# Eight-core attention and gated feed-forward kernel: new instruction orders on all five engines, new bank turns, and a TensorE that leaves its branch later

### What is the reference?

```python
# attention block; x is 16 x 512 x 128, 16 heads of 8
xn = _rms(x, g1)
Q, K, V = (einsum('bsf,ef->bse', xn, W).reshape(b, s_len, H, HD) for W in (Wq, Wk, Wv))
Q1, Q2 = split(elu(Q), 2); K1, K2 = split(elu(K), 2)
kv1 = einsum('bshe,bshd->bsed', K1, V) * SCALE      # per token, over its own heads
kv2 = einsum('bshe,bshd->bsed', K2, V) * SCALE
attn = einsum('bshe,bsed->bshd', Q1, kv1) - lmb * einsum('bshe,bsed->bshd', Q2, kv2)
attn = (1.0 - LAMBDA_INIT) * _rms(attn, g2)
attn = attn.reshape(b, s_len, E)
attn = _rms(attn, g3) + attn
out = einsum('bsf,ef->bse', gelu(einsum('bse,fe->bsf', attn, W1)), W2) + attn
# feed-forward block
h = silu(tlin(x, w1)) * tlin(x, w2)                 # 128 -> 512
h = gelu(tlin(h, h1))                               # 512 -> 512
h = gelu(tlin(h, h2))                               # 512 -> 512
ffn = tlin(h, w3)                                   # 512 -> 128
# the whole
x = x + _layernorm(attention(_layernorm(x)))
x = x + _layernorm(feed_forward(_layernorm(x)))
```

### What was edited?

Every engine's order of steps is rewritten, and `BANK_USES` with it. GpSimd makes two products fewer (the kv product of tile 1 and the w product of tile 3 go to VectorE), and some steps change engine: the reorder of k, the copy of `x_t` 1 and the token squares of pairs 0 to 2 go to ScalarE; `copy_kv_t` 2 goes to ScalarE and `copy_kv_t` 1 to VectorE. `mlp_down` 0 and 1, `w_transposes` 7 and `head_sums` 3 move ahead of the branch. TensorE waits at the end of its branch for the last output tile to be written in SBUF. Cut to the parts up to the feed-forward part, and TensorE's end:

```diff
-    KV_PRODUCTS_ON_POOL = (1, 3, 5, 7)
-    W_PRODUCTS_ON_POOL = (3, 5, 7)
+    KV_PRODUCTS_ON_POOL = (3, 5, 7)
+    W_PRODUCTS_ON_POOL = (5, 7)
...
     IDLE_MATMULS = {
-        ("x_t", 0): 14, ("qk", 0): 3, ("qk", 1): 4, ("kv_t", 0): 1, ("attn", 0): 2, ("token", 2): 5,
-        ("token", 3): 2, ("xn2_t", 0): 4, ("f1", 0, 0): 4,
+        ("x_t", 0): 14, ("qk", 0): 2, ("v", 1): 4, ("kv_t", 0): 3, ("kv", 0): 1, ("token", 3): 10,
+        ("f1", 0, 0): 4,
...
-            constants(); masks(); scales(); rstd("in", 0); rstd("in", 1); rstd("in", 2); kv_products(1); scale_w3()
-            kv_products(3); rstd("in", 3); centre_w23(); kv_products(5); w_products(3); kv_products(7)
-            w_products(5); w_products(7); rstd("attn", 0); token_squares(2); rstd("attn", 1); rstd("mid", 0)
-            tokens(2); rstd("mid", 1); normalise_mid(1); rstd("attn", 2); low("gate", 0, 0); low("gate", 0, 1)
-            low("gate", 0, 2); rstd("attn", 3); rstd("mid", 2); low("gate", 0, 3); low("gate", 1, 0)
-            low("gate", 1, 1); low("h1", 0, 0); low("h1", 0, 1); low("gate", 1, 2); low("gate", 1, 3)
-            rstd("mid", 3); low("h1", 1, 0); low("h1", 1, 2); low("h1", 1, 3); low("gate", 2, 1); low("gate", 2, 2)
-            rstd("ffn", 0); low("gate", 3, 1); rstd("ffn", 1); low("gate", 3, 2); low("h1", 2, 1); low("h1", 2, 3)
-            low("h1", 3, 0); low("h1", 3, 2); rstd("ffn", 2)
+            constants(); masks(); scales(); rstd("in", 0); rstd("in", 1); scale_w3(); rstd("in", 2); kv_products(3)
+            rstd("in", 3); centre_w23(); kv_products(5); kv_products(7); w_products(5); w_products(7)
+            rstd("attn", 0); rstd("attn", 1); rstd("mid", 0); rstd("mid", 1); token_gain(2); low("gate", 0, 0)
+            rstd("attn", 2); low("gate", 0, 1); low("gate", 0, 2); rstd("attn", 3); low("gate", 0, 3)
+            low("gate", 1, 0); low("gate", 1, 2); rstd("mid", 2); rstd("mid", 3); low("h1", 1, 2); low("h1", 1, 1)
+            rstd("ffn", 0); low("gate", 2, 0); low("gate", 2, 1); low("gate", 2, 2); low("gate", 3, 0)
+            low("gate", 2, 3); low("gate", 3, 2); rstd("ffn", 1); rstd("ffn", 2)
...
-            load_table(EXP_AND_LN); reorder("v"); copy_x_t(0); relu(0); exp(0); v_copy(1); relu(1); exp(1); v_copy(3)
-            copy_x_t(2); lambda_exp(); copy_kv_t(0); rests(0); v_copy(5); relu(2); exp(2); copy_kv_t(1); rests(1)
-            copy_x_t(3); kv_copy(3); squares(0); relu(3); v_copy(7); exp(3); rests(2); head_ln(0); head_exp(0)
-            squares(1); kv_copy(5); head_ln(1); head_exp(1); token_ln(0); copy_kv_t(3); token_exp(0); kv_copy(7)
-            token_ln(1); token_exp(1); load_table(GELU_AND_TANH); squares(2); mlp_gelu(0); mlp_gelu(1); load_table(EXP_AND_LN)
-            head_ln(2); block_squares(0); squares(3); head_exp(2); block_squares(1); head_ln(3); head_exp(3)
-            mid_squares(0); token_ln(2); token_exp(2); mid_squares(1); token_ln(3); token_exp(3)
-            load_table(GELU_AND_TANH); mlp_gelu(2); tanh(0, 0); tanh(0, 1); tanh(0, 2); block_squares(2); tanh(0, 3)
...
+            load_table(EXP_AND_LN); reorder("k"); reorder("v"); copy_x_t(0); relu(0); lambda_exp(); exp(0); copy_x_t(1)
+            v_copy(3); relu(1); exp(1); rests(0); copy_kv_t(0); copy_x_t(2); v_copy(5); relu(2); rests(1); exp(2)
+            copy_x_t(3); rests(2); squares(0); v_copy(7); relu(3); exp(3); head_ln(0); head_exp(0); squares(1)
+            token_squares(0); copy_kv_t(2); head_ln(1); head_exp(1); kv_copy(5); token_squares(1); token_ln(0)
+            token_exp(0); copy_kv_t(3); token_ln(1); token_exp(1); load_table(GELU_AND_TANH); kv_copy(7); squares(2)
+            mlp_gelu(0); mlp_gelu(1); load_table(EXP_AND_LN); block_squares(0); head_ln(2); head_exp(2); squares(3)
+            token_squares(2); block_squares(1); head_ln(3); mid_squares(0); head_exp(3); token_ln(2)
...
-            stats_in(0); reorder("k"); reorder("q"); scale_in(0); stats_in(1); gain_columns(); scale_in(1)
-            stats_in(2); copy_x_t(1); elu(0); kv_products(0); scale_in(2); stats_in(3); lambda_products(); elu(1)
-            kv_products(2); lambda_fold(); w23_sums(); w_products(0); scale_in(3); w_products(1); elu(2)
-            kv_products(4); w_products(2); elu(3); kv_products(6); copy_kv_t(2); heads(0); token_squares(0)
-            w_products(4); heads(1); token_squares(1); token_gain(0); tokens(0); w_products(6); token_gain(1)
-            tokens(1); flag(); heads(2); block_residual(0); heads(3); token_squares(3); block_residual(1)
-            token_gain(2); normalise_mid(0); xn2_high(0); token_gain(3); xn2_low(0); tokens(3); silu(0, 0)
-            silu(0, 1); silu(0, 2); gate(0, 0); high("gate", 0, 0); gate(0, 1); gate(0, 2); xn2_low(1)
...
+            stats_in(0); reorder("q"); scale_in(0); stats_in(1); scale_in(1); lambda_products(); gain_columns()
+            lambda_fold(); elu(0); stats_in(2); kv_products(0); kv_products(1); scale_in(2); elu(1); stats_in(3)
+            kv_products(2); w_products(0); w_products(1); scale_in(3); copy_kv_t(1); w23_sums(); elu(2)
+            w_products(2); w_products(3); kv_products(4); elu(3); heads(0); kv_products(6); heads(1); w_products(4)
+            flag(); token_gain(0); tokens(0); token_gain(1); tokens(1); w_products(6); heads(2); block_residual(0)
+            block_residual(1); heads(3); token_squares(3); normalise_mid(0); xn2_high(0); xn2_low(0)
+            normalise_mid(1); tokens(2); token_gain(3); tokens(3); silu(0, 0); xn2_high(1); gate(0, 0); xn2_low(1)
...
-            transpose_x(0); qk(0); v(0); transpose_x(1); qk(1); v(1); kv_transposes(0); transpose_x(2)
-            kv_transposes(1); qk(2); v(2); kv_transposes(2); kv_fold(0); kv_transposes(3); w_transposes(0)
-            kv_fold(1); transpose_x(3); w_transposes(1); qk(3); v(3); kv_transposes(4); w_transposes(2)
-            kv_transposes(5); head_sums(0); w_transposes(3); kv_fold(2); kv_transposes(6); head_sums(1)
-            token_sums(0); kv_transposes(7); w_transposes(4); kv_fold(3); token_sums(1); w_transposes(5); mlp_up(0)
-            total_rests(); w_transposes(6); mlp_up(1); head_sums(2)
...
+            transpose_x(0); qk(0); v(0); transpose_x(1); v(1); qk(1); kv_transposes(0); kv_transposes(1)
+            transpose_x(2); kv_fold(0); v(2); qk(2); kv_transposes(2); kv_transposes(3); w_transposes(0)
+            transpose_x(3); kv_fold(1); w_transposes(1); v(3); qk(3); w_transposes(2); head_sums(0)
+            w_transposes(3); kv_transposes(4); kv_transposes(5); head_sums(1); kv_transposes(6); kv_fold(2)
+            token_sums(0); kv_transposes(7); token_sums(1); total_rests(); w_transposes(4); kv_fold(3)
+            w_transposes(5); mlp_up(0); mlp_up(1); head_sums(2); mlp_down(0); w_transposes(6); w_transposes(7)
...
-                mlp_down(0); w_transposes(7); mlp_down(1); head_sums(3); token_sums(2); token_sums(3)
-                transpose_xn2(0); mlp_up(2); up("f1", 0, 0, exact); up("f1", 0, 1, exact); up("f1", 0, 2, exact)
-                mlp_down(2); up("f1", 0, 3, exact); up("f2", 0, 0, exact); mlp_up(3); up("f2", 0, 1, exact)
...
+                token_sums(2); token_sums(3); transpose_xn2(0); up("f1", 0, 0, exact); up("f1", 0, 1, exact)
+                up("f1", 0, 2, exact); up("f1", 0, 3, exact); mlp_up(2); transpose_xn2(1); up("f2", 0, 0, exact)
+                up("f2", 0, 1, exact); mlp_up(3); up("f2", 0, 2, exact); mlp_down(2); up("f1", 1, 0, exact)
+                up("f1", 1, 1, exact); mlp_down(3); hidden("h1", 0, 0, 0, 1, exact); up("f1", 1, 2, exact)
...
+                hidden("h2", 3, 2, 2, 4, exact); down(6, 0, 1); hidden("h2", 3, 3, 1, 4, exact); down(4, 0, 4)
+                down(5, 0, 4); down(6, 1, 4); down(7, 0, 4)
+
+                pe.wait_ge(out_ready, PAIRS + 1)
```

More of the change, by code:

```diff
@@ L39, in layer_program @@
     BANK_USES = [
-        [("x_t", 0), ("qk", 2), ("attn", 1), ("mlp", 1), ("token", 3), ("f2", 0, 0), ("block", 3), ("y", 0),
[15 rows of a table removed]
-        [("x_t", 2), ("attn", 0), ("token", 1), ("block", 0), ("f1", 0, 1), ("xn2_t", 1), ("f2", 1, 0),
-         ("f1", 1, 3), ("h1", 1, 1), ("h2", 1, 1), ("f1", 3, 2), ("f2", 3, 2), ("h1", 3, 1), ("h2", 3, 1)]]
+        [("x_t", 0), ("kv", 0), ("qk", 3), ("token", 0), ("mlp", 1), ("token", 2), ("mlp", 2), ("f2", 0, 2),
[16 rows of a table added]
     IDLE_MATMULS = {
-        ("x_t", 0): 14, ("qk", 0): 3, ("qk", 1): 4, ("kv_t", 0): 1, ("attn", 0): 2, ("token", 2): 5,
-        ("token", 3): 2, ("xn2_t", 0): 4, ("f1", 0, 0): 4,
+        ("x_t", 0): 14, ("qk", 0): 2, ("v", 1): 4, ("kv_t", 0): 3, ("kv", 0): 1, ("token", 3): 10,
+        ("f1", 0, 0): 4,
     }
@@ L657, in _ @@
-            token_ln(1); token_exp(1); load_table(GELU_AND_TANH); squares(2); mlp_gelu(0); mlp_gelu(1); load_table(EXP_AND_LN)
-            head_ln(2); block_squares(0); squares(3); head_exp(2); block_squares(1); head_ln(3); head_exp(3)
-            mid_squares(0); token_ln(2); token_exp(2); mid_squares(1); token_ln(3); token_exp(3)
```

(49 more changed lines are left out.)

93 lines of the change are left out of this document (45 added, 48 removed), and 31 rows, old and new, of the table BANK_USES.

### What did one profiled run look like?

The page is one execution under the profiler, slowest core; times in us unless marked ns, Lnnn a source line. Parts: engine busy times, 40 slices in busy tenths (PEclk is TensorE's granted clock), DMA queues, the critical chain, the costliest instruction groups (busy, mean ns, idle before and its releaser), DMA issues.

```text
span 104.7 us, 2051 instructions; the slowest of 8 cores (102.7 to 104.7 us)
## 1 busy us (share of the span) xinstructions
PE 92.4 (88%) x716; PEld 87.0 (83%) x716; DVE 67.0 (64%) x155; ACT 63.5 (61%) x174; POOL 52.7 (50%) x84
## 2 busy tenths in 40 slices
PE   3999969899986998989999999999999999999500
PEld 3998858789965967979999988999999999999400
DVE  0445999998859760495898994826798819600400
ACT  1404528496853689899897725759853329549700
POOL 6842876819972330779399492650056607500300
PEclk9999999999999999999999999999999999999996
DMA  2968999993000000000000000000000110000030
GB/s 53 161 126 299 336 206 332 400 424 147 6 6 0 0 3 6 0 0 0 6 0 0 0 0 0 6 0 0 0 0 6 53 50 0 3 6 0 6 105 2
DMA packets 4173, 7.20 MB, mean 69 GB/s; under 512 B 448, under 2 KB 2624, under 8 KB 3904
## 3 DMA queue, kind: packets, MB, share of 16 engines
q1 hardware_dynamic: 3728, 6.76, 20.4%
q10 hardware_dynamic: 432, 0.27, 1.2%
HBM read 3.88 MB, written 0.52 MB: 42 GB/s over the span
## 4 chain that ended last, share of the span: by engine, by line
PE 58%; DVE 18%; DMA 7%; ACT 6%; issue 4%; SPq 1%; DVEq 0%; ACTq 0%
PE ps L991 12%; PE ps L993 11%; PE ps L865 10%; DMA rows_sb<-in_rows 7%; PE ps L972 6%; PE ps L1006 6%; DVE xn L735 2%; PE ps L952 2%; PE ps L942 2%; DVE root_t L342 2%; PE ps L953 2%; DVE h_act_lo L375 2%; DVE xn L361 1%; PE ps L906 1%; PE ps L853 1%
## 5 line engine op out<-in xcount | busy, mean ns | idle before, releaser
L647 ACT ACTIVATE h_act<-ps,columns_sb 128x256 f32<-128x256 f32 x32 | 13.2, 474 | 9.0 <-PE ps L993 9.0
L865 PE MATMUL ps<-ident,prods 128*128 128x128 f32 x128 | 16.4, 275 | 0.2
L991 PE MATMUL ps<-h_act_hi,h_hi 128*128 128x256 f32 x64 | 16.2, 288 | 0.3
L991 PE MATMUL ps<-gate_act_hi,h_hi 128*128 128x256 f32 x64 | 16.2, 287 | 0.0
L993 PE MATMUL ps<-h_act_lo,h_hi 128*128 128x256 f32 x64 | 15.7, 279 | 0.0
L993 PE MATMUL ps<-gate_act_lo,h_hi 128*128 128x256 f32 x64 | 15.7, 279 | 0.0
L865 PEld LDWEIGHTS ps<-ident,prods 128*128 128x128 f32 x128 | 14.3, 142 | 1.3 <-DVE prods L336 0.4
L853 PE MATMUL ps<-ident 128*128 128x128 f32 x78 | 13.1, 327 | 1.6 <-POOL ident L408 1.6
L853 PEld LDWEIGHTS ps<-ident 128*128 128x128 f32 x78 | 12.5, 241 | 1.8 <-POOL ident L408 1.6
L375 POOL TENSOR_TENSOR gate_act_lo<-gate_act,gate_act_hi 128x256 fp32r<-128x256 f32 x12 | 8.8, 749 | 8.8 <-ACT gate_act_hi L506 8.6
L991 PEld LDWEIGHTS ps<-h_act_hi,h_hi 128*128 128x128 f32 x64 | 12.0, 188 | 0.8 <-DVE h_act_lo L375 0.7
(11 more groups left out here) (122 smaller groups left out, 206.5 us busy)
## 6 DMA issues: line engine op xcount, KB each, us to landing
h_full<-in_h_t SPq DMA_DIRECT2D x2, 1024.0 KB, 14.2
h_hi<-h_full SPq DMA_DIRECT2D x2, 1024.0 KB, 6.9
f_full<-in_f_t SPq DMA_DIRECT2D x1, 512.0 KB, 9.6
f_hi<-f_full SPq DMA_DIRECT2D x1, 512.0 KB, 8.3
out<-x SPq DMA_DIRECT2D x3, 128.0 KB, 1.9
w_sb<-in_w SPq DMA_DIRECT2D x1, 320.0 KB, 8.7
xs<-in_x SPq DMA_DIRECT2D x2, 128.0 KB, 4.9
xs<-in_x ACTq DMA_DIRECT2D x2, 128.0 KB, 5.8
```

The source lines that it names most:

```text
L647: nc.scalar.activation(act_full[name][:, p % 2, j, :], bank(name, p, j)[:, 0:PTOK], ACT.Gelu, scale=scale[:, j:j + 1]).then_inc(full_ready ...
L865: last = nc.tensor.matmul(to, source[:, b * PT:(b + 1) * PT], ident[:, :], is_transpose=True, start=(b == 0), stop=(b == blocks - 1))
L991: nc.tensor.matmul(to, w_hi[what][:, w_at], act_hi[source][:, p % 2, k, :], start=(k == 0), stop=False)
```

### How fast was the old version?

| | before |
|---|---|
| runs, us | 106.38, 106.40, 114.32; median 106.40 |
| profiled execution, us | 106.54 |
| its span, slowest core (core 2), us | 104.7 |
| spans of the eight cores, us | 102.7 to 104.7 |
| TensorE matmul busy, share of span | 88% |
| VectorE, ScalarE, GpSimd busy | 64%, 61%, 50% |

### What happened to the run time?

Change in run time: -4.1%.

| | before | after |
|---|---|---|
| runs, us | 106.38, 106.40, 106.40, 114.32 | 101.01, 102.45, 102.80, 103.54 |
| median, us | 106.40 | 102.62 |
| profiled execution, us | 106.54 | 103.54 |
| its span, slowest core, us | 104.7 | 101.8 |
| spans of the eight cores, us | 102.7 to 104.7 | 98.3 to 101.8 |

The kernel became faster: the ratio to the kernel before is 0.9586, with a 95% interval of 0.9533 to 0.9639, or 4.4 us (3.8 to 5.0) of 106.4. The median above also counts two slow executions, 102.80 and 103.54 us, each over 1.5% above the fastest; the ratio rests on the other two.

The account below looks back on a forecast made before the run. Until about 50 us TensorE is fed late, afterwards bound by its own work. About 1.7 + 1.6 + 1.4 - 2.4 = 2.3 us saved, taken as 2.2: 104.2 us predicted, 8 times in 10 between 102.3 and 106.3 us.

Parts of the forecast that it names:

- The squaring takes 1.85 us because VectorE is held: First half, VectorE: a squaring on SBUF, 0.42 us later on, is held while GpSimd works; removing this gives about 1.4 us.
- Scaling pair 1 first and freeing pair 2's scaling give 1.7 + 1.6 us: First half, VectorE: scaling pair 1 before the gain columns gives about 1.7 us, unholding pair 2's 2.17 us scaling 1.6.
- the products moved to VectorE cost 2.4 us: First half: two products of about 1.22 us on VectorE replace GpSimd's at 1.95 us, adding 2.4 us of VectorE work.
- The 1.7 us of the gain columns: First half: VectorE sits 1.75 us at the gain columns awaiting the row transfer, pair 1's scaling behind; about 1.7 us gain.
- the stretch that was named as fed late: Until about 50 us VectorE, ScalarE and GpSimd feed TensorE late; it is busy 7.99 of 10 us from 30 to 40.
- The second half: After about 50 us: TensorE's own work, unchanged, busy 9.99 of 10 us from 80 to 90; it cannot give much.
- The wait at the end: End of the kernel: TensorE's wait lies beside the last store and should cost or give at most a few tenths.
- The way to the other side: First half: more ScalarE work brings four or five in-order waits of about 0.5 us; 108 us; slower by over 2%: 0.09.

Follow-up runs that it names:

- four other parts: Kernel before with squares on ScalarE, pair 1 scaled first, two products on VectorE, MLP steps ahead of w transposes, pair 1's token norm directly after pair 0's: ratio 0.9853.
- three other parts: Kernel before with squares on ScalarE, pair 1 scaled first, two products on VectorE, plus MLP steps ahead of the w product 6 and 7 transposes: ratio 0.9945.

### Why was the prediction wrong?

The direction was right and the size was not: 104.2 us was forecast, 2.2 us less than before, with 102.3 us as the low end, and the ratio of 0.9586 makes about 102.0 us.

**The main cause of the measured outcome** is that the new orders of the engines shorten the one serial chain of the front part: head norm, token norm, MLP, second table load, two layer norms. From the first q and k product to the first feed-forward product it takes 36.07 us after and 40.31 us before (means of the cores whose clock was full throughout that part), 4.2 us, and the times differ by 4.4 us. The traces say where:

- TensorE sums the squares for the first head norm 0.54 us after they are ready (core 4) and no longer 3.35 us, behind 24 transposes. The sums start 16.47 us behind the first q and k product, before 19.31: 2.8 us. This is the largest piece. It is read from the traces; no run put these sums back. Four kernels with parts of the change and TensorE's old order up to there kept them at 18.9 to 19.2 us.
- The weight read of 1.9 us no longer stands between those sums and the logarithm. Put back into the kernel after, it delays the logarithm by 1.4 us. In the kernel before it ended 0.38 us before the sums were there, so by itself it cost nothing there.
- The squaring of pair 0 is out of GpSimd's way. That saves 1.8 us from the logarithm to the end of the squaring, but pair 0's token sums, 0.14 us behind it before, stand 2.3 us behind it after.
- From those token sums to the first table load it takes 2.94 us in place of 4.28, as pair 1's token norm follows pair 0's at once. In the kernel before, with four other parts, that order brought 0.7 us.

With three places undone in the kernel after (the squares back on VectorE, the late weight read, w product 6 ahead of pair 1's MLP) the ratio to the kernel before is 0.9979 (0.9929 to 1.0028) and the front part takes 40.20 us. So the new orders bring nothing without these places. But they are not the whole of what changed: the first head sums stay early in that kernel, and it loses between the two table loads (4.9 us against 2.8 before and after) what it keeps there. The place of the MLP is one that the new orders must have, not one that held the kernel before: moving it into the kernel before, with three other parts, left it at 0.9945. No run took the new bank turns or the moved idle matmuls apart from the orders.

**"The squaring takes 1.85 us because VectorE is held; 1.4 us."** Right, also in size. ScalarE's squares alone, in the kernel before, shortened the front part by 1.44 us; put back on VectorE in the kernel after they lengthened it by 1.38 us, and the squaring took 1.71 us beside GpSimd's product and 0.42 us with GpSimd idle. That it is the hold and not the work moved is seen where the late weight read carries the squaring past GpSimd's product: from the head logarithm to the token sums the kernel then takes 0.3 us more than after, with the held squaring 1.6 us more. The long squaring did not quite end with GpSimd's product at 32.0 us, as the forecast read it, but 0.3 us behind it. The Trainium skill's page "SBUF — State Buffer", section "SBUF: two separate sides", says that VectorE and GpSimd take turns at a shared port pair, by an exclusive lock held for a whole instruction, where VectorE runs a two-port mode or reads two SBUF inputs. By that rule the trace agrees: held steps end within 0.3 us of GpSimd's, however short their own work is.

**"Scaling pair 1 first and freeing pair 2's scaling give 1.7 + 1.6 us, the products moved to VectorE cost 2.4 us."** Wrong, and this is the step of the sum that failed by its method: the terms were taken from how long VectorE's steps lasted or waited, not from what the chain waits for. With all of them in the kernel before, beside the squares, the front part took 38.87 us, the same as with the squares alone. The scaling of pair 2 did shrink, from 2.17 to 0.60 us, and the two products cost nothing that shows. The 1.7 us of the gain columns were too many besides: scaled first, pair 1 still waits 1.15 us for GpSimd's reciprocal roots. TensorE's waits fell by 0.7 us against the kernel with the squares alone (2.6 to 1.9 us, core 4), and even that did not shorten the front part, as the chain began later anyway, at the first head sums, which stood behind 24 transposes on TensorE.

**What the sum left out** was the larger half: the new order of TensorE and ScalarE in the stretch that was named as fed late. It had no term and was counted as a risk only. The earlier head sums alone are 2.8 us by the traces. In the kernel after, one w product put back ahead of the MLP cost 1.76 us in the front part, and the late weight read 1.40 us. A place in an order is costed by the first thing behind it that waits: after, the first feed-forward product follows ScalarE's second table load by 8.88 us on every core to within 0.1 us, so what delays that load delays all behind it.

**"The second half is TensorE's own work, the same before and after."** Nearly. From the first feed-forward product to TensorE's last matmul it took 49.51 us before and 48.63 us after, and 48.6 us in every kernel with the new order of that part; 0.9 us of the 4.4 lie there. About 0.14 of them are clock: two cores before ran 4.5 us of it at a granted clock of 0.81, and the other six took 49.37 us. The trace lists no wait of TensorE's matmuls there in either kernel, but short gaps of 0.31 us in all before and none after (core 4); no run here took that stretch apart.

**"The wait at the end costs or gives at most a few tenths."** A little low: the stretch from VectorE's last step to the end is 4.38 to 4.48 us in the five kernels with the wait and 3.77 to 4.13 us in the six without, about half a microsecond on the spans; taking the wait out of the kernel after brought 0.7 us of it. The comparison of times does not resolve it.

**The way to the other side**, in-order waits on a ScalarE with more work, did not come: ScalarE is busy 9.40 us of 10 from 30 to 40 us, and TensorE waits for it 0.5 us in all from 5 to 50 us.

### What carries over to other kernels?

Where engines run hand-written orders, follow one serial chain through all of them and look at what stands ahead of each of its steps in its queue; work without a near reader (a weight check, a product for a later tile) belongs behind the chain's steps, not ahead. Price a shortened step by the chain, not by its own duration and not by another engine's waits alone: of two holds of about 1.5 us on VectorE, one was worth 1.4 us and one nothing, although TensorE waited less. A reorder that pays in a full set of orders can cost when it is moved alone. Undoing a place in the better kernel tells what it is worth there, not what it had cost in the worse kernel; the start of each step of the chain, side by side in both, tells that.

### What did the runs show of the hardware?

- VectorE is held by GpSimd on the smallest steps as well: the product of one column for lambda took 0.88 us before, beside a GpSimd product, and 0.16 us after. Steps of VectorE that read PSUM beside GpSimd were not stretched (a product of 1,024 columns takes 1.22 us with GpSimd at work, before, and 1.21 us with it idle, in the kernel with the squares put back). The casts of the hidden activations fell from 441 to 289 ns on the mean and their low parts on VectorE from 728 to 437 ns, and yet TensorE was full there in both kernels, so that this relief brought at most the 0.9 us that the feed-forward part became shorter.
- A hand-placed table load takes 1.28 us, and the next step of ScalarE starts right behind it (after, on core 4: load at 32.15 us, next step at 33.44 us). The Trainium skill's page "ScalarE: Activation LUTs", section "What ACT_TABLE_LOAD costs", has about 1283 ns for the load and a drain of about 1380 ns besides; the first agrees with the trace, a drain of that length does not show here.
- The new GpSimd order can wait for a transfer ahead of a short step that the front part needs. Core 3 after takes 30.40 us from the first q and k product to the second table load, against 26.62 us on core 4:

```profile
13.28 1.28 POOL L459 TENSOR_TENSOR w_sb<-w_sb,rows_sb 128x512 f32<-128x512 f32 x1 [4.99 <-DMA w_sb<-in_w]
14.52 0.23 POOL L450 TENSOR_SCALAR arg_in<-in_stats 128x2 f32<-128x2 f32 x1
```

The statistics of pair 2 stand 5 us behind weights that land at 13.3 us, and TensorE then waits 1.30 us for pair 2's scaling. Core 3 had a second loss: its clock was granted at 0.50 for 3.4 us from 18.7 us on. At full clock the wait is seen in the kernel without the wait at the end, which has the same front part: the core on which GpSimd waited 4.5 us for these weights took 28.39 us for that stretch, the fastest core, on which it waited 2.5 us, 26.61 us. No run took the wait away.

- TensorE's clock fell on some cores. In the front part the granted clock was 0.50 (1.2 in place of 2.4 GHz) for 3.4 us on two cores after, on one with the squares put back, on four with the three places undone, and on none before. Core 4 with the three places undone, where TensorE had stood 0.50 and 1.25 us just before:

```profile
30.48 1.92 PE L863 MATMUL ps<-ident,prods 128*128 128x128 f32 x8 [1.25 <-DVE prods L313]
...
33.90 1.06 PE L863 MATMUL ps<-ident,prods 128*128 128x128 f32 x8
```

The same eight transposes take 1.92 us in that stretch and 1.06 us right behind it. Such a stretch lengthens the mean of the cores without being a cost of the place that was moved, so compare cores whose clock was full.
